# Second attention stage: loops over steps and head groups replaced by plain instructions

### Which function is being tuned?

```python
x = x + attn_a(layernorm(x))       # 16 x 512 x 256, float32, windowed attention
x = x + ffn(layernorm(x))          # 16 experts, 256 -> 1024 -> 256, one expert a token
x = x + attn_b(layernorm(x))       # the stage that is changed
x = x + ffn(layernorm(x))

def attn_b(x, ...):                # 16 heads of 16, causal, batch of 16
    Q, K, V = heads(x @ wq.T + bq), heads(x @ wk.T + bk), heads(x @ wv.T + bv)
    scores = where(causal, -1e9, Q @ K.T / 4)
    scores = scores * head_gates[:, :, None, None]   # from the mean of x, two small MLPs
    return (softmax(scores) @ V).reshape(b, l, d) @ wo.T + bo
```

### Which lines change?

Each engine's 19 steps are now written out with k as a plain number, and the inner loops over the groups of heads become plain repetitions. Every address and every wait value in the stage becomes a constant. Operations, their order on each engine, tiles and semaphores stay the same.

```diff
-        def steps(eng, step, ch=None, marks=0):
+        def steps(step):
             step(0, 0, proj=True, s=False, t=False, fin=False)
             step(1, 1, proj=True, s=True, t=False, fin=False)
             step(2, 0, proj=True, s=True, t=True, fin=False)
-            with eng.Fori(0, (BATCH - 4) // 2) as i:
-                if ch:
-                    ch.enter(i, 2 * marks)
-                step(2 * i + 3, 1, half=i + 1)
-                step(2 * i + 4, 0, half=i + 2)
-            if ch:
-                ch.leave((BATCH - 4) // 2)
-            step(BATCH - 1, 1)
+            for k in range(3, BATCH):
+                step(k, k % 2)
             step(BATCH, 0, proj=False)
             step(BATCH + 1, 1, proj=False, s=False)
             step(BATCH + 2, 0, proj=False, s=False, t=False)
...
# GpSimd
-                    with pool.Fori(0, HG) as j:
+                    for j in range(HG):
                         pool.wait_ge(va_ok, k - 1)
                         pool.wait_ge(pv_ps, HG * (k - 2) + j + 1)
...
# ScalarE
-                    with act.Fori(0, HG) as j:
+                    for j in range(HG):
                         group = HG * (k - 2) + j
...
# VectorE
-                    with dve.Fori(0, HG - 1) as j:
+                    for j in range(HG - 1):
                         if s:
                             for g in range(GH):
                                 maxima(k, par, GH * j + g)
...
# TensorE
-                with pe.Fori(0, HG) as j:
+                for j in range(HG):
 
                     for g in range(GH):
                         if t:
...
-            steps(pe, step)
+            steps(step)
```

More of the change, by code:

```diff
@@ L1276, in _, with step @@
                 sp.dma_start(bias3[i:i + 1, :], bpart[0:1, i, :]).then_inc(bias_in, 16)
-            def step(k, par, proj=True, s=True, t=True, fin=True, half=None):
-                if proj and not (isinstance(k, int) and k == BATCH - 1):
+            def step(k, par, proj=True, s=True, t=True, fin=True):
+                if proj and k < BATCH - 1:
                     sp.wait_ge(staged, BT * (k + 1))
@@ L1310, in _ @@
                 sp.dma_start(ks[KR:KM, par, :, :].rearrange("p h (i n) -> p (h i) n", n=P), ones_b[0:3, :].unsqueeze(1).to_broadcast([3, HEADS * BT, P])).then_inc(ones_in, 16)
-            steps(sp, step)
+            steps(step)
             sp.wait_ge(x_out, 16 * BATCH)
@@ L1361, in step @@
                     pool.tensor_tensor(vs[:, 0, :, :], va[:, 1 - par, 1, :, :], vs[:, 1, :, :], ALU.add).then_inc(vs_ok, 1)
-            steps(pool, step, ch, 3)
+            steps(step)
         @block.scalar
@@ L1439, in step @@
                                 nc.scalar.activation(pt[:, g, lo:hi], p_t[:, :, :].rearrange("p a n -> p (a n)")[:, lo:hi], ACT.Exp).then_inc(exp_ev, 1)
-            steps(act, step)
+            steps(step)
         @block.vector
@@ L1576, in _ @@
             normalise(0)
-            steps(dve, step, ch, 5)
+            steps(step)
         @block.tensor
@@ L1626, in _, with step @@
             pe.sem_inc(ot_ok, 1)
-            def step(k, par, proj=True, s=True, t=True, fin=True, half=None):
-                half = k // 2 if half is None else half
+            def step(k, par, proj=True, s=True, t=True, fin=True):
+                half = k // 2
                 if t:
```

### What did one profiled run look like?

The page is one execution under the profiler, slowest core; times in us unless marked ns, Lnnn a source line. Parts: engine busy times, 40 slices in busy tenths (PEclk is TensorE's granted clock), DMA queues, the critical chain, the costliest instruction groups (busy, mean ns, idle before and its releaser), DMA issues. The chain is left out here.

```text
span 3237.6 us, 45295 instructions
## 1 busy us (share of the span) xinstructions
PE 2576.5 (80%) x14125; PEld 1699.4 (52%) x14125; DVE 1758.7 (54%) x3288; ACT 884.8 (27%) x1566; POOL 972.9 (30%) x542
## 2 busy tenths in 40 slices
PE   1866656644659999976599999999998867899998
PEld 1544434433546666643255555555555457566666
DVE  6499999996442222227456656665665436222221
ACT  0222222210441100101044444444444445001110
POOL 0156666663261111110342333233232016111111
PEclk6978787776659999988599999999999865899999
DMA  3000000000752332232845565655556045223331
GB/s 141 1 0 27 33 32 36 29 26 14 278 207 78 117 117 94 105 102 85 130 88 99 95 104 104 98 95 95 104 98 99 28 169 194 84 99 112 111 113 47
DMA packets 221324, 298.54 MB, mean 92 GB/s; under 512 B 20573, under 2 KB 195709, under 8 KB 218186
## 3 DMA queue, kind: packets, MB, share of 16 engines
q1 hardware_dynamic: 202122, 253.54, 31.8%
q0 software_dynamic: 12448, 32.64, 2.8%
q10 hardware_dynamic: 6688, 11.54, 1.0%
HBM read 197.09 MB, written 101.07 MB: 92 GB/s over the span
## 5 line engine op out<-in xcount | busy, mean ns | idle before, releaser
L1567 DVE TENSOR_REDUCE b_mneg<-b_p_s 128x512 f32 (+7 forms) x1024 | 430.9, 483 | 56.5 <-PE b_p_s L1741 48.9
L1439 ACT ACTIVATE b_pt<-b_p_t 128x512 f32<-128x512 f32 (+1 forms) x512 | 342.7, 704 | 316.5 <-PE b_p_t L1753 315.4
L1740 PE MATMUL b_p_s<-b_ks,b_qs 96*128 x1024 | 251.2, 312 | 23.3 <-DMA b_ks<-parts 20.0
L1752 PE MATMUL b_p_t<-b_qs,b_ks 99*128 x1024 | 238.2, 304 | 27.0 <-DVE b_xr L1529 12.1
L542 PE MATMUL a_p_c<-a_ident,a_grp 128*128 128x128 f32 x512 | 80.9, 314 | 213.5 <-DVE a_grp L440 213.5
L1079 PE MATMUL n_p_y<-n_w,n_hT 128*128 128x256 f32 x1024 | 225.0, 380 | 1.6 <-issue 0.8
L1079 PE MATMUL m_p_y<-m_w,m_hT 128*128 128x256 f32 x1024 | 225.0, 380 | 1.5 <-issue 0.8
L1070 PE MATMUL n_p_h<-n_xeT,n_w 128*128 128x512 f32 x512 | 224.0, 596 | 0.9 <-DVE n_xeT L964 0.9
L1070 PE MATMUL m_p_h<-m_xeT,m_w 128*128 128x512 f32 x512 | 224.0, 596 | 0.9 <-DVE m_xeT L964 0.9
L1079 PEld LDWEIGHTS n_p_y<-n_w,n_hT 128*128 128x128 f32 x1024 | 193.2, 190 | 31.0 <-issue 5.3
L1079 PEld LDWEIGHTS m_p_y<-m_w,m_hT 128*128 128x128 f32 x1024 | 193.2, 190 | 30.9 <-issue 5.3
(11 more groups left out here) (414 smaller groups left out, 4900.7 us busy)
## 6 DMA issues: line engine op xcount, KB each, us to landing
m_w<-in_L_ffn_w SPq DMA_DIRECT2D x32, 1024.0 KB, 8.6
n_w<-in_L_ffn_w SPq DMA_DIRECT2D x32, 1024.0 KB, 8.3
parts<-b_qp SPq DMA_DIRECT2D x16, 1536.0 KB, 6.0
b_qs<-parts SPq DMA_DIRECT2D x192, 128.0 KB, 4.5
b_ks<-parts SPq DMA_DIRECT2D x192, 128.0 KB, 7.4
rows<-m_ye ACTq DMA_DIRECT2D x16, 520.0 KB, 16.2
m_xe<-rows SPq DMA_DIRECT2D x16, 520.0 KB, 3.6
n_xe<-rows SPq DMA_DIRECT2D x16, 520.0 KB, 3.6
```

The lines of the kernel that those rows point to most:

```text
L1439: nc.scalar.activation(pt[:, g, lo:hi], p_t[:, :, :].rearrange("p a n -> p (a n)")[:, lo:hi], ACT.Exp).then_inc(exp_ev, 1)
L1567: red = lambda i, src: V.tensor_reduce(to(i), src, AX.X, ALU.max, negate=True)
L1740: mm(p_s[:, m, lo:hi], query(i), keys(i), start=True, stop=False, skip_group_check=True)
L1752: mm(p_t[:, bank, lo:lo + SEQ - j * P], key(j), queries(j), start=True, stop=False, skip_group_check=True)
```

### How fast was the old version?

| | |
|---|---|
| median of 3 runs | 3230.7 us |
| span of the profiled execution | 3237.6 us |
| mean granted TensorE clock | 0.878 |
| busy: PE, PEld, DVE, ACT, POOL | 80%, 52%, 54%, 27%, 30% |
| 1750 to 1850 us (second attention): PE, DVE, ACT, POOL busy | 93.50, 65.46, 47.05, 29.55 us |
| 1750 to 1850 us: granted clock, DMA share | 1.00, 0.55 |
| 2050 to 2150 us: PE, DVE, ACT, POOL busy | 92.07, 59.06, 41.29, 32.45 us |

### What did the forecast say?

In the second attention TensorE and VectorE share the groups' pace; TensorE leads the stretch between. Savings of 8.6, 4.2 and some 4 us sum to about 17 us (0.5%), giving 3214 us, range 3200 to 3236.

### What happened to the run time?

The edit saved 1.2% of the run time.

The changed kernel takes 3198.9 us (median of 4 runs, 3189.1 to 3200.5) against 3232.9 us before (4 runs, 3229.8 to 3236.4): ratio 0.9884, 95% interval 0.9867 to 0.9901.

A forecast was written before the change was run, and what follows sets the result against it.

The forecast's parts named there:

- the right sign: Whole kernel: the change was predicted to make it faster, chance 0.73, against same 0.12 and slower 0.15.
- the step that failed: Groups of heads, second attention: VectorE's sixteen reductions run back to back for about 7 us, then wait 1.3 us for TensorE's sums.
- The term for the groups: Groups of heads, second attention: 0.18 us less for each of three groups in 16 steps, 8.6 us.
- The stretch up to the first output sum: From a step's last copy to the first output sum: 0.35 us less for 12 steps, 4.2 us.
- The entry into the groups: TensorE's register operations before a group's first scores and loop entries: 0.2 to 0.3 us a step, some 4 us over 16.
- The risk named: TensorE's code: 60 to 80 new 16 KB packets each stall about 0.5 us, 35 us lost, about 3250 us; slower 0.15.

### Why the prediction had the right sign and half the size

**Main cause.** The kernel became 34 us faster (ratio 0.9884, interval 0.9867 to 0.9901) mainly because TensorE no longer has an instruction that computes a head's address between a wait and the weight load behind it. With TensorE alone written out the ratio was 0.9901, 32 us; with VectorE alone 0.9987; with ScalarE, GpSimd and the DMA queue 0.9999. With one plain semaphore instruction put back behind each of TensorE's five waits of a head, in the changed kernel, groups of heads went from 9.06 to 9.26 us, and 19 us were lost again. That it is the address and not the value of the wait shows in two more runs: with TensorE's loop over the groups written out and its loop over the steps kept, so that addresses were constant and wait values still came from registers, a group took 9.06 us; with the steps written out and the loop over the groups kept it took 9.36 to 9.45. It is not the branch of the inner loop either: the handover from head to head inside a group, where no branch stands, fell from 0.484 to 0.365 us in the first of these two. The semaphore instruction shows that the place behind the wait makes half of the groups' gain; how the other half divides was not separated.

**What bounds the groups.** The prediction said that VectorE's sixteen reductions run back to back for 7 us, and that TensorE shares the pace. That they run back to back was the step that failed, and with it the price of a group. The row of the reductions was a merged one: between the last reduction of a head and the first of the next lay 0.484 us where 0.338 would do. VectorE waited there for TensorE, and TensorE, for its scores, for VectorE's reductions: a cycle, in which each hop from a wait to a load counts. TensorE's register instructions are in no busy share, so a TensorE 92 to 96% busy looked filled with work.

**The term for the groups.** Copy to copy, a looped group of heads took 9.43 us and the fourth 9.25, and the prediction took the fourth as the time of a plain group. But there only VectorE's part stood outside the inner loop; TensorE still looped. So it priced 0.18 us for each of three groups, 0.54 us a step. Plain groups take 9.06 us, and all four gain: 1.30 us a step. Over the twelve looped steps alone that is 15.6 us instead of 6.5, the largest miss of the sum.

**The prefix and the entry.** The stretch up to the first output sum was priced at 0.35 us a step, from the one plain step of the kernel before, and gave 0.48 in the mean of steps 3 to 14. The entry into the groups, priced by estimate at 0.2 to 0.3 us a step together with TensorE's own register operations, gave 0.46 (0.3 in odd and 0.6 in even steps). The prices came from VectorE's rows; TensorE's own register instructions and its inner loop's branch of 0.21 us had no term of their own. Over the twelve steps all parts together gave 27 us where the prediction's terms come to some 14.

**The code.** The risk named, that each of 60 to 80 new packets of code comes late and stalls TensorE by 0.5 us, did not happen: TensorE's instruction queue went from 34 to 84 packets, and no stretch between the groups is more than 0.04 us off the others. The Trainium skill says the same of straight code (Runtime: NRT & Kernel Launch, Instruction fetch mechanics: the sequencer fetches the next 16 KiB block while it executes the current one, and the crossing is mostly hidden), and the trace agrees. The danger lay elsewhere, in a loop that grew: with TensorE's groups written out inside its loop over steps, five taken branches cost 5.3 to 5.9 us each, and the whole gain was gone (ratio 1.0006, interval 0.9995 to 1.0017). The same section of the Trainium skill gives TensorE room for 2048 instructions, and says that a taken branch whose target is outside the current window of two 16 KiB pages (512 instructions) has to wait for a fetch. The runs agree with the room and not with the window: a body of 2156 instructions was fetched at each turn, while one of 940, more than two pages, turned in 0.21 us without a packet.

**The rest.** In the profiled executions 27 us lie between the first reductions of steps 3 and 15, where the clock and the number of matmuls are unchanged, and 8 us in the other steps of the second attention. What the other stages differ by wasn't looked into.

### What carries over to other kernels?

Where two engines hand work back and forth several times a microsecond, look at what stands between each wait and its instruction: a register-computed address there costs its hop each time, in no busy share, and a merged row of the timeline hides the gap it makes. Write out the loop that gives the addresses, on the engine that leads; the others can keep their loops (VectorE's gave 4 us here, the remaining three nothing). Then take care that an outer loop left around it stays short, or write that out as well: with TensorE's outer loop left and grown to 2156 instructions nothing was gained here (ratio 1.0006), with both of its loops written out 1.0% (0.9901).

### What did the runs show of the hardware?

- A register-valued wait on a weight load cost nothing when only its value came from a register (groups of 9.06 us, against 9.15 with TensorE's values constant too, VectorE looped in both); with an address from a register the wait moved to an instruction of 0.05 us of its own, and the load began 0.10 to 0.13 us after that one.
- A plain semaphore instruction of 0.05 us in the same place did half of that damage (groups of 9.26 us, against 9.06 without it and 9.43 with the register instructions).
- A taken branch of TensorE took 0.21 us with a body of 940 instructions, and 5.3 to 5.9 us, with 45 instruction packets in 600 us, with one of 2156; the granted clock fell to the lower of its two levels for 3 to 7 us about each such stall. Where between these two bodies it changes was not measured.
- Straight code, about 970 weight loads and matmuls of TensorE in each step of 61.3 us (5,811 and 5,810 in twelve steps), was fetched beside a DMA share of 0.61 with no visible stall (38 instruction packets in 600 us).
